# Scaling the second experts' rows at the bank and scattering them with addition, with a memory-to-memory copy for the output

**Profile.** One profiled execution on the slowest core, in us unless ns is written; L12 is line 12 of the kernel. 1 busy time (PEld: TensorE's weight loads), 2 busy tenths in 40 slices (PEclk: granted clock), 3 DMA queues, 4 the chain that ended last, 5 costly groups with the idle time before them and its releaser, 6 DMA issues.

```text
span 827.3 us, 14329 instructions
## 1 busy us (share of the span) xinstructions
PE 614.7 (74%) x4155; PEld 410.4 (50%) x4155; DVE 566.2 (68%) x1563; ACT 446.1 (54%) x966; POOL 412.2 (50%) x438
## 2 busy tenths in 40 slices
PE   3598888778789777998987787778722215999991
PEld 1244344334334377988984343445221114888880
DVE  2768979879898786778856586968266665444443
ACT  2296887786778659767752444345310012555542
POOL 3416537376858562554545677854300004666741
PEclk9999999889989879999998999999855555999996
DMA  6488998556769584555746101000120000111216
GB/s 170 156 298 281 297 320 295 211 176 217 234 211 303 158 237 129 163 191 161 190 113 245 32 23 39 23 1 13 24 104 2 0 0 26 46 45 46 51 31 163
DMA packets 98613, 112.22 MB, mean 136 GB/s; under 512 B 12197, under 2 KB 81642, under 8 KB 98154
## 3 DMA queue, kind: packets, MB, share of 16 engines
q1 hardware_dynamic: 71850, 86.25, 32.3%
q0 software_dynamic: 7168, 15.61, 6.4%
q10 hardware_dynamic: 19520, 9.44, 4.0%
HBM read 84.19 MB, written 24.44 MB: 131 GB/s over the span
## 4 chain that ended last, share of the span: by engine, by line
PE 39%; DVE 34%; ACT 8%; DMA 6%; issue 6%; SPq 3%; POOL 2%; DVEq 1%; ACTq 0%; POOLq 0%
PE PS L2350 4%; PE PS L2163 4%; DMA oh<-index 4%; DVE NMp L1576 4%; PE PS L2326 3%; PE PS L2331 3%; PE PS L2176 3%; DVE oh L1477 2%; PE PS L2341 2%; PE PS L2235 2%; PE PS L2233 2%; PE PS L2278 1%; PE PS L2147 1%; DVE pk L1512 1%; DVE xn L1160 1%
## 5 line engine op out<-in xcount | busy, mean ns | idle before, releaser
L704 POOL DMA_INDIRECT yb<-ys,yrow x64 | 62.8, 981 | 56.4 <-PE PS L2163 21.7
L652 POOL DMA_INDIRECT xs<-xn,row x64 | 70.7, 1105 | 38.5 <-DVE row L1338 20.6
L795 POOL DMA_INDIRECT xg<-xrows,tok x39 | 37.5, 961 | 103.8 <-issue 103.5
L2046 PE MATMUL PS<-oh,T 128*128 128x512 bf16 x240 | 69.9, 402 | 15.6 <-ACT oh L943 15.2
L1477 DVE TENSOR_SCALAR oh<-oh,pcol 128x2048 bf16<-128x2048 bf16 x80 | 65.3, 816 | 18.8 <-DMA oh<-index 17.4
L2051 PE MATMUL PS<-oh,T 128*32 128x512 bf16 x960 | 70.9, 404 | 0.0
L2163 PE MATMUL PS<-xT,wgu 128*96 128x128 f32 x512 | 70.6, 284 | 0.0
L942 ACT ACTIVATE oh<-oh,pcol 128x512 bf16<-128x512 bf16 x80 | 57.7, 721 | 14.8 <-DMA oh<-index 14.8
L2163 PEld LDWEIGHTS PS<-xT,wgu 128*96 128x96 f32 x512 | 63.5, 172 | 0.0
L2060 PE MATMUL PS<-ident,gs 128*128 128x128 f32 x320 | 54.5, 295 | 11.0 <-ACT vv L964 10.6
L943 ACT ACTIVATE oh<-oh,pcol 128x512 bf16<-128x512 bf16 x80 | 57.8, 722 | 2.6
(11 more groups left out here) (413 smaller groups left out, 1631.9 us busy)
## 6 DMA issues: line engine op xcount, KB each, us to landing
oh<-index SPq DMA_DIRECT2D x80, 512.0 KB, 4.0
oh<-index SPq DMA_DIRECT2D x80, 128.0 KB, 5.2
x<-xs SPq DMA_DIRECT2D x128, 64.0 KB
ys<-y ACTq DMA_DIRECT2D x64, 128.0 KB
w<-in_w SPq DMA_DIRECT2D x8, 384.0 KB, 5.5
xs<-nil SPq DMA_DIRECT2D x7, 320.0 KB
xs<-nil SPq DMA_DIRECT2D x32, 64.0 KB
wg1r<-in_wg SPq DMA_DIRECT2D x1, 2048.0 KB, 8.4
```

The source lines that it names most:

```text
L652: pool.indirect_dma_start(xs[:], bass.IndirectOffsetOnAxis(ap=row0[:, QT * b + t, k:k + 1], axis=0), xn1[:, b % 2, t, :], None).then_inc(s ...
L704: pool.indirect_dma_start(yb[:, b % 2, t, k, :], None, ys[b // 2][:], bass.IndirectOffsetOnAxis(ap=yrow0[:, QT * b + t, k:k + 1], axis=0))\
L2046: pe.matmul(o, T2[:, b % 2, p, n // NK, :], oh[:, slot, GH, :], start=(p == 0), stop=False, skip_group_check=True)
```

**Timings so far.**

| what | value |
|---|---|
| three executions, median (lowest to highest) | 824.59 us (820.13 to 828.25) |
| profiled execution, a further one: its span (first to last instruction) | 827.3 us |
| profiled execution: its own device time | not recorded |
| mean granted TensorE clock, share of full speed | 0.886 |
| busy over the span: PE, DVE, ACT, POOL | 74%, 68%, 54%, 50% |
| gathers of the tile loop, L795 on POOL | 39 of 961 ns |
| scatters of the tile loop, L800 on POOL | 39 of 990 ns |
| copies of bank 7, L1866 on DVE | 39 of 290 ns |

**Reference program.**

```python
# _L1_ffn_ref: xf [2048, 128], 8 experts, two for each token, hidden width 512
logits = xf @ gate_W.T
pi = _sinkhorn(-logits)                        # 20 iterations over rows and columns
_, top_idx = jax.lax.top_k(pi, 2)
g = jnp.einsum('nd,efd->enf', xf, W_gate)
u = jnp.einsum('nd,efd->enf', xf, W_up)
y = jnp.einsum('enf,edf->end', jax.nn.silu(g) * u, W_down)
for k in range(2):
    out = out + y[top_idx[:, k], n_ar] * pi[:, k:k + 1]
# and around it: xf is the normalised x, and the result is x + out
```

**Patch.** VectorE now multiplies each row by its share while it copies bank 7 to `yo`. To have the share in the lane, `xrows` rows are two values longer: a DMA writes the first two columns of `sE` behind each token's row, the gather brings 520 bytes for each row, and two small VectorE operations in each tile pick the share of the first or of the second expert. SyncE also copies the residual `XR` to a new array `total` in memory, one sequence at a time, as it stores `xrows`. The scatters go to `total` by token and add to what is there. As two scatters may name the same token, each waits until the one before it has landed. After the last, four copies from memory to memory, two issued by SyncE and two by ScalarE, bring `total` to the output; the loads of `zrows`, the scaling and the sums go.

```diff
...
 TILES = K1 * TOKENS // P + E1 - 1
-PAD_ROW = K1 * TOKENS
-SCALED_RESULTS = tuple((b, (1,)) for b in range(B))
 LANES_MADE = 4
...
         ys = [nc.dram_tensor("ys%d" % n, [PART_TILES * P, D], F32).ap() for n in range(PARTS)]
-        xrows = nc.dram_tensor("xrows", [TOKENS, D], F32).ap()
-        zrows = nc.dram_tensor("zrows", [PAD_ROW + TILES * P, D], F32).ap()
+        xrows = nc.dram_tensor("xrows", [TOKENS, D + K1], F32).ap()
+        total = nc.dram_tensor("total", [TOKENS + TILES * P, D], F32).ap()
...
         dst = fsb("dst", [P, TILES], I32)
-        xg = fsb("xg", [P, XBUFS, D])
+        xg = fsb("xg", [P, XBUFS, D + K1])
         xgh = fsb("xgh", [D, 2, P], F32R)
...
         yo = fsb("yo", [P, YBUFS, D])
-        zb = fsb("zb", [P, B, K1, QT, D])
+        chosen1 = fsb("chosen1", [P, K1, TILES])
+        share1 = fsb("share1", [P, 2, TILES])
         f_ctx.close()
...
                     sp.wait_ge(s["xrows_out"], 16 * b)
-                sp.dma_start(xrows[b * S:(b + 1) * S].rearrange("(t p) d -> p t d", p=P), xn3[:, b % 2]).then_inc(s["xrows_out"], 16)
+                rows = slice(b * S, (b + 1) * S)
+                sp.dma_start(xrows[rows, 0:D].rearrange("(t p) d -> p t d", p=P), xn3[:, b % 2]).then_inc(s["xrows_out"], 16)
+                sp.dma_start(total[rows].rearrange("(t p) d -> p t d", p=P), XR[:, b * QT:(b + 1) * QT]).then_inc(s["rows_kept"], 16)
...
+            sp.wait_ge(s["shares_ready"], 1)
+            sp.dma_start(xrows[:, D:D + K1].rearrange("(t p) k -> p t k", p=P), sE[:, :, 0:K1]).then_inc(s["xrows_out"], 16)
+
             for j in range(YBUFS):
                 sp.wait_ge(s["scattered%d" % j], 16 * (QT * K0 + len(range(j, TILES, YBUFS))))
-            results = zrows[0:PAD_ROW].rearrange("(k c p) d -> p k c d", k=K1, p=P)
-            for b in range(B):
-                sp.dma_start(zb[:, b, 0], results[:, 0, b * QT:(b + 1) * QT]).then_inc(s["z_in%d" % b], 16)
-            for b in range(B):
-                sp.wait_ge(s["x_sum"], b + 1)
-                sp.dma_start(out[b:b + 1].rearrange("a (t p) d -> p (a t) d", p=P), XR[:, b * QT:(b + 1) * QT])\
+            for b in range(B // 2):
+                sp.dma_start(out[b].rearrange("(p r) d -> p (r d)", p=P), total[b * S:(b + 1) * S].rearrange("(p r) d -> p (r d)", p=P))\
                   .then_inc(s["out_in"], 16)
...
             split_expert(2 * E1 - 1)
-            pool.wait_ge(s["xrows_out"], 16 * B)
+            pool.wait_ge(s["xrows_out"], 16 * (B + 1))
...
                 if i >= XBUFS:
-                    pool.wait_ge(s["xg_ps"], i - XBUFS + 1)
+                    pool.wait_ge(s["xgl_ready"], i - XBUFS + 1)
                 pool.indirect_dma_start(xg[:, i % XBUFS, :], None, xrows[:],
...
                 pool.wait_ge(s["yo_ready"], i + 1)
-                pool.indirect_dma_start(zrows[:], bass.IndirectOffsetOnAxis(ap=dst[:, i:i + 1], axis=0),
-                                        yo[:, i % YBUFS, :], None).then_inc(s["scattered%d" % (i % YBUFS)], 16)
+                if i == 0:
+                    pool.wait_ge(s["rows_kept"], 16 * B)
+                else:
+                    pool.wait_ge(s["scattered%d" % ((i - 1) % YBUFS)], 16 * (QT * K0 + (i - 1) // YBUFS + 1))
+                pool.indirect_dma_start(total[:], bass.IndirectOffsetOnAxis(ap=dst[:, i:i + 1], axis=0),
+                                        yo[:, i % YBUFS, :], None, compute_op=ALU.add).then_inc(s["scattered%d" % (i % YBUFS)], 16)
...
                 act.wait_ge(s["scattered%d" % j], 16 * (QT * K0 + len(range(j, TILES, YBUFS))))
-            results = zrows[0:PAD_ROW].rearrange("(k c p) d -> p k c d", k=K1, p=P)
-            for b in range(B):
-                act.dma_start(zb[:, b, 1], results[:, 1, b * QT:(b + 1) * QT]).then_inc(s["z_in%d" % b], 16)
-            for b, ks in SCALED_RESULTS:
-                act.wait_ge(s["z_in%d" % b], 16 * K1)
-                for k in ks:
-                    for t in range(QT):
-                        last = act.mul(zb[:, b, k, t, :], zb[:, b, k, t, :], sE[:, b * QT + t, k:k + 1])
-                last.then_inc(s["z_scaled"], 1)
+            for b in range(B // 2, B):
+                act.dma_start(out[b].rearrange("(p r) d -> p (r d)", p=P), total[b * S:(b + 1) * S].rearrange("(p r) d -> p (r d)", p=P))\
+                   .then_inc(s["out_in"], 16)
...
             c.link(dve.tensor_tensor(sE[:], sE[:], keepm[:], ALU.mult))
+            dve.sem_inc(s["shares_ready"], 1)
...
             c.link(dve.tensor_tensor(tabv[:, 0, :], tabv[:, 0, :], spare[:], ALU.add))
-            c.link(dve.tensor_tensor(dst[:], rowi[:], tabv[:, 0, :], ALU.add))
+            c.tick(dve.tensor_tensor(dst[:], tok[:], tabv[:, 0, :], ALU.add))
+            c.link(dve.tensor_scalar(chosen1[:, 1], tabv[:, 2, :], float(NT), None, ALU.is_ge))
+            c.link(dve.tensor_tensor(chosen1[:, 0], table[:, 0], chosen1[:, 1], ALU.subtract))
...
                 dve.wait_ge(s["xgh_ready"], i + 1)
+                x = xg[:, i % XBUFS]
+                c.link(dve.tensor_scalar(share1[:, 0, i:i + 1], x[:, D:D + 1], chosen1[:, 0, i:i + 1], None, ALU.mult))
+                c.tick(dve.scalar_tensor_tensor(out=share1[:, 1, i:i + 1], in0=x[:, D + 1:D + 2], scalar=chosen1[:, 1, i:i + 1],
+                                                in1=share1[:, 0, i:i + 1], op0=ALU.mult, op1=ALU.add))
                 if i >= 2:
...
                         dve.wait_ge(s["scattered%d" % ((i - 2) % YBUFS)], 16 * (QT * K0 + (i - 2) // YBUFS))
-                    dve.tensor_copy(yo[:, (i - 2) % YBUFS, :], PS[:, 7, 0:P]).then_inc(s["yo_ready"], 1)
-
-            for i in range(B):
-                dve.wait_ge(s["z_in%d" % i], 16 * K1)
-                scaled = dict(SCALED_RESULTS).get(i, ())
-                rows = XR[:, i * QT:(i + 1) * QT]
-                for k in range(K1):
-                    if k in scaled:
-                        dve.wait_ge(s["z_scaled"], [b for b, _ in SCALED_RESULTS].index(i) + 1)
-                        last = dve.tensor_tensor(rows, rows, zb[:, i, k], ALU.add)
-                    for t in range(0 if k in scaled else QT):
-                        row = i * QT + t
-                        last = dve.scalar_tensor_tensor(out=XR[:, row, :], in0=zb[:, i, k, t, :], scalar=sE[:, row, k:k + 1],
-                                                        in1=XR[:, row, :], op0=ALU.mult, op1=ALU.add)
-                    if k < K1 - 1:
-                        c.link(last)
-                last.then_inc(s["x_sum"], 1)
+                    if i >= TILES:
+                        c.settle()
+                    dve.tensor_scalar(yo[:, (i - 2) % YBUFS, :], PS[:, 7, 0:P], share1[:, 1, i - 2:i - 1], None, ALU.mult).then_inc(s["yo_ready"], 1)
...
                     pe.wait_ge(s["xgl_ready"], i)
-                pe.transpose(PS[:, 0, 0:P], xg[:, i % XBUFS, :], ident[:]).then_inc(s["xg_ps"], 1)
+                pe.transpose(PS[:, 0, 0:P], xg[:, i % XBUFS, 0:D], ident[:]).then_inc(s["xg_ps"], 1)
...
     pc[:, 4] = -(slot == 2).astype(f)
-    pc[:, 5] = PAD_ROW + p
+    pc[:, 5] = TOKENS + p
     pc[:, 6] = 1
...
     pc[:, 8 + GH] = EPS
...
```

More of the change, by code:

```diff
@@ L409, in seq_kernel @@
             att_normed att_scaled beta_added x3_ready var3 rs3 xn3_ready xrows_out
-            pool_step dve_step act_step x_sum out_in
+            pool_step dve_step act_step out_in
             expert_in experts1_split picked ranked tiles_made lanes_made owners_made tile_table_ps tile_table_made
-            z_scaled z_in0 z_in1 z_in2 z_in3
+            shares_ready rows_kept
             xg_ps xgh_ready xgl_ready gate_ps upp_ps sg1_ready h1_ready hT1_ps hT1_ready y1_ps yo_ready
```

**Forecast.** The prediction took TensorE (2.83 us a tile) to bound the loop before, and scatters waiting for landings (3.4 us) after. Its sum was 824.6 - 8 (tail) + 22 (loop) + 1 (last landing) = about 839 us; predicted 838, range 815 to 862.

**After the run.** The kernel now needs 5.6% more time.

| what | before | after |
|---|---|---|
| median | 824.91 us | 879.03 us |
| lowest to highest, 4 executions each | 820.13 to 828.25 | 867.53 to 883.83 |
| profiled execution: device time, span | not recorded, 827.3 | 877.41, 875.3 |
| mean granted TensorE clock, profiled execution | 0.886 | 0.881 |

The ratio is 1.0555, with a 95% interval of 1.0478 to 1.0631: slower by 5.6%. It is taken from the undisturbed executions alone, after the change two of the four (877.41 and 867.53 us), which is why it is lower than the quotient of the two medians.

A forecast was written before the change was run, and what follows sets the result against it.

The forecast's parts named there:

- The direction: Whole kernel: slower, predicted 838 us; chances slower 0.57, same 0.23, faster 0.2.
- a chain of landings bounds the loop: Tile loop: each scatter waits for the previous landing; 3.4 us a tile, 0.57 us more for each of 39, 22 us.
- The landing of an adding scatter: Tile loop: 3.0 to 3.5 us, likeliest 3.25, as the addition must read the target row before writing; plain scatter 2.3 us.
- The restart of GpSimd: Tile loop, between a landing and the next scatter: 0.1 to 0.2 us.
- One round for all: Tile loop: one likeliest round of landing plus restart, 3.4 us, taken for each of 39 tiles.
- Passing it on to TensorE: Tile loop: three buffers soon pass the longer scatter round on to TensorE; 0.57 us more for each tile.
- The tail: Behind the last landing: 14.8 us before; the copy with its issue takes 6 to 7 us, so 8 us less.
- VectorE's small operations: Tile loop: the two operations fit in VectorE's idle time; no time added in the sum.
- the write of the shares: Before the loop: over before the tile table is made; no time added in the sum.
- The way to the other side: Tile loop: adding scatter lands under 2.7 us, TensorE keeps the pace, only the tail counts, 816 us; faster given 0.2.

**Why the prediction was wrong.**

The main cause of the outcome is the chain that the waits make: each of 39 adding scatters starts only when the one before has landed, and such a round takes 4.21 us where TensorE needs 2.83 for a tile, so the loop from first to last scatter grew from 105.3 to 160.0 us. Most of it takes both, the wait and the addition: beside 105.9 us with neither, the addition alone makes the loop 5.4 us longer, the wait alone 19.2 and the two together 54.1. With the addition kept and the waits taken away the kernel took 0.9922 of the time before (824.09 us beside 829.27); with the waits kept and plain writes 1.0107; with neither 0.9879; with both 1.0555.

- *The direction, and that a chain of landings bounds the loop,* were right: scatters in series were to take the place of TensorE, for 838 us in all. (The terms add up to 839.6; "about 839" and 838 are a little under their own sum.) The range ended at 862, and 879 came, because the round of that chain was sized too small: 3.4 us forecast, 4.21 measured.
- *The landing of an adding scatter*, estimated at 3.25 us, was nearly right: mostly 3.2 to 3.4 us in the chain and 3.38 on average, against 2.25 for most plain ones. It was put down to a read of the target row; no run separates that from the 0.60 us more for which GpSimd is busy issuing such a scatter (1.59 us instead of 0.99), or from its 112 more packets. The Trainium skill's page "Collectives: The Full Stack" (section "The bandwidth ceiling: the fold count and why AG ≠ RS ≠ AR", on why ReduceScatter is half of AllGather) says of the adding step of a collective that the sum costs no time but takes two source reads, with a descriptor each. Here the packets of a scatter grew from 32 to 144, the same way but by more than twice, and no run looked at descriptors themselves.
- *The restart of GpSimd*, from a landing to the start of the next scatter, is the step that failed. It was put at 0.1 to 0.2 us; it is 0.73 to 0.77 us in most rounds, in two of them 1.57, and 0.83 on average. At 0.68 us more for each of 38 rounds this is 26 us of the 33 by which the loop's growth was under-estimated (54.7 us against 22). Some 0.47 us of it come from where the wait stands: with the two waits swapped, so that the landing is waited for by the scatter instruction itself, the restart is 0.26 us, the loop 18.8 us shorter and the kernel at 1.0309 instead of 1.0555. The trace of before shows a restart only behind a wait joined to the scatter, 0.27 us behind VectorE's fill; even that is more than was taken.
- *One round for all.* The sum took the likeliest landing and restart for each round. In a serial chain the slow ones count in full: a landing of 3.3 us and a restart of 0.73 make 4.03, the mean round was 4.21, for which slow restarts did as much as slow landings (one took 5.03 us). With plain writes in series it was the same, 3.29 us where 2.3 and 0.73 make 3.03, with landings up to 3.84 us and one restart of 2.37. The remainder of the 33 us is 5 for landings of 3.38 instead of 3.25 and 2 because the rounds before the change averaged 2.77 us and not 2.83. What makes single rounds slow is not shown.
- *Passing it on to TensorE* came as said: from the third scatter on, at 715.23 us, the chain of waits is landings.
- *The tail* was forecast 8 us shorter and is 9.3 us shorter (14.8 to 5.5 us). The run with neither wait nor addition, whose loop is about as long as before, shows what it is worth, 1.2%. VectorE's small operations (0.21 and 0.22 us for each tile), the rows of 520 bytes and the write of the shares cost nothing that can be seen: that run's loop took 105.9 us, before 105.3, and the shares landed 4.0 us after 674.7 while the first gather starts at 693.4.
- *The way to the other side*, 816 us if TensorE keeps the pace, was well priced (0.9879 of 824.91 is 815), but it needed a round of landing and restart under 2.83 us, and even plain landings of 2.25 us with a restart of 0.73 miss that.

The Trainium skill's page "DMA: Bandwidth & Descriptors" (section "Anatomy of one DMA") puts about 2 us of fixed time on each DMA, most of it the write's confirmation. By that rule a chain of scatters that wait for each other pays it every time. The trace agrees for a plain scatter of 64 KB, with 2.25 us; an adding one took 3.2 to 3.4, about 1 us more. No run here tried another size.

**What to carry to other kernels.**

Before making transfers wait for each other, write down one whole round, landing plus restart of the issuing engine, and set it against the pace of the loop; take the restart from a place where that engine waits in the same form, and allow for slow rounds, which a serial chain cannot hide. Additions into memory were cheap here as long as no two of them could meet and none had to wait: 39 of them to rows that differ cost 0.4% without waits, with waits 6.8% (both ratios to the run with neither; the second compares runs of two sessions, each against the kernel before). Where an instruction has two waits, the one that ends last belongs on the instruction itself; in these kernels that was the one written first.

**What the runs showed of the hardware.**

- A wait in an instruction of its own on GpSimd ahead of an indirect DMA put the start 0.73 to 0.77 us behind the landing in 29 of 35 rounds; joined to the DMA it was 0.26 us, with the wait of its own already met.
- An indirect scatter of 128 rows of 512 bytes with addition keeps GpSimd busy for 1.59 us, without for 0.99, and moves 144 packets instead of 32.
- With addition and no waits, GpSimd issues a scatter and a gather every 3.18 us (1.59, 0.98 and two gaps of 0.30), and becomes the slowest engine of this loop, whose TensorE work takes 2.83 us.
- Behind a landing that released both engines, the profile names VectorE's fill as the releaser of a scatter that does not read what was filled; only counting the tiles showed it.
